# Experts of an adaLN layer: one coefficient product for each pair of feature tiles

**Trace summary.** How to read it: one execution, slowest core, us unless ns; L and a number is a source line. 1 busy time by engine, 2 the same in 40 slices (tenths; PEclk the granted TensorE clock), 3 DMA queues, 4 the chain that set the end, 5 groups by cost and what they waited for, 6 DMA issues and landing times. The chain is left out here.

```text
span 374.6 us, 9282 instructions; the slowest of 8 cores (372.7 to 374.6 us)
## 1 busy us (share of the span) xinstructions
PE 355.9 (95%) x3426; PEld 313.3 (84%) x3426; DVE 294.8 (79%) x625; ACT 260.6 (70%) x702; POOL 209.2 (56%) x186
## 2 busy tenths in 40 slices
PE   7988999998999999999999999999999989999995
PEld 4555779888989999999998999998888747999895
DVE  3499989989998997897899799779654568657765
ACT  2662877797788977978887897867855244675563
POOL 0248467457637745875584592674040255799854
PEclk9999999999999999999999999999999999999999
DMA  7980030310040150051024008301811059700000
GB/s 177 314 264 1 24 150 0 120 53 3 13 161 2 45 184 3 2 168 61 2 73 156 2 2 223 95 2 36 241 64 58 0 141 312 225 1 2 0 3 28
DMA packets 9548, 31.90 MB, mean 85 GB/s; under 512 B 2016, under 2 KB 2752, under 8 KB 8352
## 3 DMA queue, kind: packets, MB, share of 16 engines
q1 hardware_dynamic: 9216, 30.79, 26.5%
q10 hardware_dynamic: 288, 0.52, 0.4%
HBM read 31.05 MB, written 0.26 MB: 84 GB/s over the span
## 5 line engine op out<-in xcount | busy, mean ns | idle before, releaser
L1376 POOL TENSOR_TENSOR Wl<-W,Wh 128x512 fp32r<-128x512 f32 x48 | 61.7, 1293 | 68.8 <-ACT Wh L973 53.6
L1028 ACT ACTIVATE XZ<-ps 128x512 f16<-128x512 f32 x80 | 46.3, 605 | 15.6 <-PE ps L480 15.4
L403 PE MATMUL ps<-hh,Wh 128*128 128x256 f32 x192 | 54.7, 307 | 1.8 <-DVE PT L1563 0.6
L1384 POOL TENSOR_TENSOR U<-Araw,ident 128x512 f16<-128x512 f32 (+1 forms) x32 | 41.4, 1303 | 22.9 <-DVE Araw L1555 22.8
L404 PE MATMUL ps<-hh,Wl 128*128 128x256 f32 x192 | 49.9, 282 | 0.0
L1582 DVE TENSOR_TENSOR N<-ps,mlev 128x256 f16<-128x256 f32 x96 | 37.8, 416 | 7.4 <-PE ps L467 7.2
L1513 DVE SCALAR_TENSOR_TENSOR rawv<-ps,W,rawv 128x255 f32<-128x255 f32 (+2 forms) x96 | 41.6, 474 | 0.8
L403 PEld LDWEIGHTS ps<-hh,Wh 128*128 128x128 f32 x192 | 36.3, 189 | 4.9 <-issue 3.2
L408 PE MATMUL ps<-hl,Wh 128*128 128x256 f32 x192 | 38.5, 282 | 0.0
L1036 ACT ACTIVATE Y<-ps 128x512 f32<-128x512 f32 x48 | 28.8, 600 | 11.8 <-PE ps L498 9.9
L404 PEld LDWEIGHTS ps<-hh,Wl 128*128 128x128 f32 x192 | 36.6, 191 | 0.0
(11 more groups left out here) (221 smaller groups left out, 1019.9 us busy)
## 6 DMA issues: line engine op xcount, KB each, us to landing
W<-in_wh SPq DMA_DIRECT2D x7, 1552.0 KB, 8.1
F_rest<-in_fw SPq DMA_DIRECT2D x16, 384.0 KB, 11.1
WO<-in_wo SPq DMA_DIRECT2D x8, 512.0 KB, 3.8
W<-in_fw SPq DMA_DIRECT2D x8, 384.0 KB, 6.1
N<-in_ident SPq DMA_DIRECT2D x6, 256.0 KB, 10.1
W<-in_wh SPq DMA_DIRECT2D x1, 1280.0 KB, 9.4
late<-in_wmod_rest SPq DMA_DIRECT2D x1, 1024.0 KB, 7.2
esel<-in_esel SPq DMA_DIRECT2D x1, 528.0 KB, 9.1
```

Source lines behind the costliest of these rows:

```text
L403: pe.matmul(out, Wh[s][:, b, h, :], k.hh[:, h, :], start=(h == 0), stop=False)
L1028: ins = act.activation(both, bank(step).rearrange("p (w j b) -> p w j b", w=2, b=b), ACT.Copy)
L1376: pool.tensor_tensor(Wl[s][:], projection_weights(n, step), Wh[s][:].bitcast(fp32), ALU.subtract) \
L1384: pool.tensor_tensor(out[:, 4 * c:4 * c + 4, :], Araw[:, c].rearrange("p b v t -> p (b v) t"), k.ident[:].unsqueeze(1).broadcast_to([P, 4, ...
```

**Starting point.**

| | us |
|---|---|
| median of 3 runs | 376.79 (376.35 to 377.49) |
| profiled execution, its own time | 376.4 |
| its span (slowest core, core 4) | 374.6 |
| TensorE busy, whole span | 355.9 (95%) |
| TensorE busy, 320 to 330 | 10.00 of 10 |
| TensorE busy, 330 to 340 | 9.61 of 10 |
| TensorE busy, 340 to 350 | 9.27 of 10 |
| TensorE busy, 350 to 360 | 9.74 of 10 |
| GpSimd busy, 330 to 340 | 10.00 of 10 |
| VectorE busy, 340 to 350 | 8.02 of 10 |

**Reference program.**

```python
weights, indices = _gate(xt, gate_w)          # 4 of 16 experts per token
combine = einsum('tk,tke->te', weights, one_hot(indices, E))
h1 = einsum('td,eid->tei', xt, W1)
h3 = einsum('td,eid->tei', xt, W3)
g = silu(h1) * h3 * combine[:, :, None]
y = einsum('tei,edi->td', g, W2)
z = silu(xt @ Ws1.T) * (xt @ Ws3.T) @ Ws2.T
x = x + gb * (y + z)
```

**Modification.** Each expert's 176 features are cut into two runs of 88. The first runs of all experts form 11 tiles and the second runs 11 others, and these tiles are interleaved, so that tiles 2p and 2p + 1 have the same expert in each row. The features are only reordered (in `inner1`, `inner3` and `inner2` alike). `esel` has 11 matrices instead of 22, `weigh` runs for even tiles only, and `scale` reads the pair's bank for both tiles. The bank's reuse waits for `inner_done` of the pair before last.

```diff
--- before.py
+++ after.py
@@ -2163,10 +2163,10 @@
 
             def weigh(s):
 
-                n = routed[s]
-                if n > 2:
-                    pe.wait_ge(inner_done, s - 1)
-                pe.matmul(weight_bank[n % 2], k.esel[0:96, TILE_ORDER[s], :], csplit[:], start=True, stop=True) \
+                pair = TILE_ORDER[s] // 2
+                if pair >= 2:
+                    pe.wait_ge(inner_done, s - 2)
+                pe.matmul(weight_bank[(pair + 1) % 2], k.esel[0:96, pair, :], csplit[:], start=True, stop=True) \
                   .then_inc(weight_done, 1)
 
             def down(s):
@@ -2224,11 +2224,10 @@
             up(AHEAD)
             pe.wait_ge(csplit_done, 2)
             weigh(FIRST)
-            weigh(FIRST + 1)
             for s in range(FIRST, STEPS):
                 if s + LAG < STEPS:
                     up(s + LAG)
-                if s + 2 < STEPS:
+                if TILE_ORDER[s] % 2 == 0 and s + 2 < STEPS:
                     weigh(s + 2)
                 if s > FIRST:
                     down(s - 1)
@@ -2347,10 +2346,11 @@
 
             def scale(s):
                 dve.wait_ge(half_done, s + 1)
-                dve.wait_ge(weight_done, routed[s])
+                pair = TILE_ORDER[s] // 2
+                dve.wait_ge(weight_done, pair + 1)
                 if s >= FIRST + 2:
                     dve.wait_ge(innerl_done, routed[s] - 2)
-                dve.tensor_tensor(inner[s % 2][:], halves[s % HALVES][:], weight_bank[routed[s] % 2], ALU.mult) \
+                dve.tensor_tensor(inner[s % 2][:], halves[s % HALVES][:], weight_bank[(pair + 1) % 2], ALU.mult) \
                    .then_inc(inner_done, 1)
 
             norm.standardise(dve, k, k.stats2_done, moments_done, var_done, rstd_done, xn_done)
@@ -2473,7 +2473,7 @@
         k.stats2_done = ctx.enter_context(nc.semaphore("ln2_stats_done"))
         k.Ft = sb("Ft", [P, 4 * TAIL])
         k.F2t = sb("F2t", [TAIL, HID])
-        k.esel = sb("esel", [96, ROUTED, P], k.bf16)
+        k.esel = sb("esel", [96, ROUTED // 2, P], k.bf16)
         k.w_loaded = [ctx.enter_context(nc.semaphore(f"w_loaded{s}")) for s in (0, 1)]
         k.f_early = [ctx.enter_context(nc.semaphore(f"f_early{s}")) for s in (0, 1)]
         k.tail_loaded, k.wmod_rest_in, k.stored = (
@@ -2519,6 +2519,10 @@
     inner3 = np.concatenate([a["L0_ffn_W3"].reshape(-1, HID), a["L0_ffn_Ws3"]], axis=0)
     inner2 = np.concatenate([a["L0_ffn_W2"].transpose(0, 2, 1).reshape(-1, HID), a["L0_ffn_Ws2"].T], axis=0)
     full = FTILES * P
+    row = np.arange(ROUTED // 2 * P)
+    row = row // (INNER // 2) * INNER + row % (INNER // 2)
+    row = (row.reshape(-1, 1, P) + np.array([0, INNER // 2])[:, None]).reshape(-1)
+    inner1, inner3, inner2 = (np.concatenate([w[row], w[len(row):]], axis=0) for w in (inner1, inner3, inner2))
 
     def tiles(w):
         return w[:full].reshape(FTILES, P, KH, P).transpose(0, 3, 2, 1).reshape(FTILES, P, KH * P)
@@ -2536,7 +2540,7 @@
                                        & (i[:, None] // b > first_cols(b) // b), -1, 0)) for b in LEVELS], axis=1)
     r = np.arange(96)
     dsel = r[:, None] % 32 == np.arange(NV)
-    of = (np.arange(ROUTED * P) // INNER).reshape(ROUTED, P)
+    of = (np.arange(ROUTED // 2 * P) // (INNER // 2)).reshape(ROUTED // 2, P)
     esel = r[:, None, None] % 32 == of
     e = np.arange(EXPERTS)
     low = np.broadcast_to(e[None, :] < e[:, None], (P, EXPERTS, EXPERTS))
```

**Outcome.** The kernel needs nearly the same time, 0.22% less.

The changed kernel takes 376.0 us (median of 15 runs, 375.53 to 376.48) beside 376.79 us for the kernel before in the same comparison. The ratio is 0.9978, with a 95% interval from 0.9970 to 0.9986, so about 0.8 us less.

What follows compares the result with a forecast made beforehand. The prediction took TensorE as nearly full but in step with a chain over the other engines. Gains of 0.25 us while `up` runs and 0.25 us after it gave 376.79 - 0.5 = 376.3 us, range 375.2 to 377.1 us.

Steps and rivals of the forecast that it cites:

- At most 1.4 us, if TensorE alone sets the end: Upper bound on TensorE: 11 removed coefficient products at 0.13 us each, 1.4 us, most of it expected to be lost.
- Products beside a stall are lost: While `up` runs: both products in a stalled stretch lie beside the chain, so removing one only lengthens the wait.
- A few products outside stalls, 0.25 us: While `up` runs: of some twelve products about four lie outside stalls, and half of them go, winning 0.25 us.
- The stalls stay as they are: While `up` runs: TensorE's five stalls for the scaled features' low part, 1.7 us in all, were taken as given.
- Up to 0.25 us after the last `up`: After the last `up`: another engine holds the pace; seven steps win at most about 0.04 us each, 0.25 us together.
- The way to lose, more subtractions that meet GpSimd's: Shifted timing makes more VectorE subtractions take 1.33 us; two or three more 0.5 us stalls would give 377.6 us.

**Why the prediction was right in its range and wrong in its parts.**

The forecast was 376.3 us in a range of 375.2 to 377.1; 376.0 us came, 0.8 us less than before, where 0.5 us less was forecast. The main cause of the gain: the product taken out of every second step shortens that step of TensorE from 2.27 to 2.15 us, and so VectorE's subtraction reaches the point at which it has to wait for GpSimd one tile later. That leaves two stalled pairs of steps instead of three (TensorE's long waits are at tiles 4, 6 and 8 before and at 5 and 7 after). With unused products in the place of the removed ones the kernel was back at 1.0002 of the time before.

- **At most 1.4 us, if TensorE alone sets the end.** It did not. Between tile 0 and tile 12 the removed products gave 0.87 us, stalls included, and nothing afterwards.
- **Products beside a stall are lost.** Right. A stalled pair of steps takes 5.07 us in both kernels (343.28 to 348.35 before, 346.26 to 351.33 after), with two products in it before and one after.
- **A few products outside stalls, 0.25 us.** Too small: 0.37 us. The four steps that are unstalled in both kernels take 2.54 + 2.27 + 2.55 + 2.26 = 9.62 us before and 2.55 + 2.14 + 2.42 + 2.14 = 9.25 us after. Three of these four steps lost their product, where the prediction let half of them.
- **The stalls stay as they are.** This is the step that failed. It took the stalls' number as given, and looked for a change in it only on the losing side. One stalled pair became two ordinary steps, 5.07 us against 2.28 + 2.28 = 4.56 us: 0.51 us, the larger part. When all products but one were left out, the subtraction never fell behind a conversion of up weights, each step from tile 1 to tile 10 took 2.15 us, and the middle took 25.22 us instead of 27.30. When GpSimd's conversions of the up weights were left out instead, with the products as in the changed kernel, no subtraction there took over 0.45 us and the middle took 25.78 us.
- **Up to 0.25 us after the last `up`.** Wrong: nothing. That stretch takes 9.02 us in both kernels, and 9.03 us with the products put back there or with none at all. The prediction had compared a step of 0.90 us with the 0.855 us of the last four, and took the difference for what a product costs. But the last of those four ends with its own six matmuls, without a wait for a next tile, and that alone makes the mean smaller. TensorE's timeline of the kernel before shows steps of the same length with and without a product. A product lies at 366.92, ahead of the `down` that starts at 366.99, and none ahead of the later ones; the five starts are 366.10, 366.99, 367.88, 368.76 and 369.64 us.

```profile
366.99 0.38 PE L2185 MATMUL ps_ffn<-W2h,innerh 128*128 128x256 f32 x1
...
367.88 0.39 PE L2185 MATMUL ps_ffn<-W2h,innerh 128*128 128x256 f32 x1
```

  It also let seven steps win, though the change takes a product out of four of them. GpSimd, which it named for the pace, is not the limit: without its subtraction for the down weights the stretch is still 8.85 us. What sets the pace of 0.89 us is read from the changed kernel's timeline of VectorE (start us, us), and was not isolated by a run:

```profile
363.46 0.42 DVE L2353 TENSOR_TENSOR inner<-half,ps_ffn 128x256 f32<-128x256 f32 x1
363.80 0.42 DVE L2344 TENSOR_TENSOR innerl<-inner,innerh 128x256 fp32r<-128x256 f32 x1
364.35 0.42 DVE L2353 TENSOR_TENSOR inner<-half,ps_ffn 128x256 f32<-128x256 f32 x1
```

  `scale` of the next tile may overwrite `inner` only when the subtraction just issued has ended: 363.80 + 0.42 = 364.22, and it starts at 364.35. ScalarE, with two operations of 0.42 us in each such step, is nearly as full, and the two were not told apart.
- **The way to lose, more subtractions that meet GpSimd's.** The mechanism was the right one and acted in favour. Subtractions of 1.0 us or more were six before (1.53, 1.32, 1.32, 1.31, 1.32, 1.00) and four after (1.53, 1.32, 1.31, 1.31).

The two errors had opposite signs, 0.6 us too little while `up` runs and 0.25 us too much at the end. That the total came out closer than its terms is luck.

**What to carry to other kernels.**

Where two engines run loops of nearly the same length and one blocks the other, 0.12 us more or less in a step does not add up linearly: compare the two steps (here 2.27 or 2.15 against about 2.15 us), follow the distance between the two starts from tile to tile, and see at which tile it crosses zero. Price a removed instruction apart for stalled steps, for unstalled ones and for the end, and ask of the stalls whether they come as often. Where spans of two executions differ in a part that was not touched, measure the touched stretch by itself.

**What the runs showed of the hardware.**

A `tensor_tensor` of VectorE whose two inputs are both in SBUF (`innerl`, 128 x 256) takes 0.42 us alone. When it starts inside an operation of GpSimd, it ends about 0.3 us after that operation: 1.53 us when it started 0.03 us behind a 1.28 us conversion, 0.43 us when it started 0.06 us ahead of one (GpSimd's `W2l` before it then had 0.09 us left to run, 338.78 + 0.73 = 339.51 against 339.42, and the subtraction ended 0.34 us after it). `inner`, which reads one input from PSUM, takes 411 to 423 ns in all 22 instances of the kernel before, also inside GpSimd's operations. GpSimd loses as well: `W2l` takes 0.73 us alone and 0.92 us when VectorE's blocked subtraction ends in it, and a conversion 1.5 us instead of 1.28 us when VectorE started first.

The Trainium skill, "SBUF — State Buffer", section "Who interferes with whom", states that a VectorE instruction with two SBUF inputs contends with a GpSimd instruction that reads SBUF, that the order of issue decides which of the two is blocked, and that a VectorE instruction with at most one SBUF input, outside the two-port modes, does not contend. This case's traces agree: the subtraction took 1.53 us behind a conversion and 0.43 us ahead of one, which then took 1.52 us itself, and `inner` took no more than 0.42 us.

Less work on an engine made the kernel slower: with `W2l` left out GpSimd was no longer behind, and from tile 2 on its conversions started 0.26 us ahead of VectorE's subtraction. The changed kernel's ratio of 0.9978 became 1.0025.
